# State-space stage of a hybrid block: eight passes over the groups, a loop of six replaced by straight-line code

## The chip, the cores and the metric

The kernel runs on one core of a Trainium2 chip. The metric is the device time of one execution in microseconds. The engines named here are TensorE (PE for its matmuls, PEld for its weight loads, which one sequencer issues together), VectorE (DVE), ScalarE (ACT), GpSimd (POOL) and the queue that issues all transfers (SP). A q behind an engine's name stands for its sequencer.

## What is computed

Two layers on a float32 input of 2 x 512 tokens x 512 channels, each `x + A(norm(x)) + F(norm(x))`. In layer 0, A is attention with 32 heads and F a gated feed-forward net. In layer 1, F is a linear layer with LoRA and A is the state-space layer, which the change is about. Cut to what matters, with H = 128 heads of P = 64, G = 8 groups, N = 128:

```python
proj = x @ in_proj_w.T                       # gate 8192, x 8192, B 1024, C 1024, dt 128
xBC = silu(causal_conv4(xBC) + conv_b)       # 4 taps over the tokens, per channel
dA = softplus(dt + dt_bias) * A; cum = cumsum(dA)            # within a chunk
scores = (C_i . B_j) * exp(cum_i - cum_j) * dt_j   (j <= i)  # per head
y = scores @ x                                               # inside the chunk
state = exp(cum_last) * state + sum_j dt_j exp(cum_last - cum_j) x_j B_j^T
y += C * exp(cum) @ previous_state + D * x                   # D per head
g = y * silu(gate); g = g * rsqrt(mean(g*g per group) + eps) * norm_w
out = g @ out_w.T
```

## The kernel before

The kernel runs in stages: first norm, projections, attention with the first feed-forward net, its down projection, the state-space stage (`emit_ssm`), and the output stage (`emit_out`). The engines are programmed one by one and are kept together by semaphores; the order on each is written out by hand.

The state-space stage makes eight passes, one for each group of 16 heads. A pass has 16 steps: 2 units of 8 heads x 8 chunks of 128 tokens. Two kinds of work are interleaved on TensorE. One is the input projection of weight tiles, two tiles of PSUM in turn: a tile is 24 matmuls of 128x512 (`product`, lines 145 to 147, three matmuls for one product because each float32 operand is split in two parts). The other is the step itself: transposes of x (line 1329), the chunk's state (line 1352), and the outputs (lines 1368 and 1373). A list `ENTRIES` of 20 entries gives the order of the tiles of a group (B, C, four-by-four gates and x tiles, "turn B", the transposes of line 1317, and "products", the matmuls C·B of line 1312), and `AT` gives the step in which each is made. The list runs ahead: a pass g begins with entry 12 of its own group and ends with entry 11 of group g + 1.

So around the start of a pass TensorE does this: in step 14, "turn B" (line 1317), for which the buffer must be free, that is, DVE's convolution of an earlier x tile done (`slot_free`, line 1298; the convolution is three multiply-adds, line 1579, one for each tap, and its scalar operand is a column of a table, addressed by the group). Then the tile of gate 3; step 15's outputs; "products" (line 1312); and the transposes of the next pass's step 0 (line 1329). Then the next pass begins with tile x4 (line 145), whose buffer must be free from gate 3: ACT must have run the silu of line 1457, the last thing that ACT computes in a pass but for a split of weights. Ahead of it stand the exponential of line 1485 and two loads of activation tables.

The body of a pass is one function for each queue, `body(g, last)`, called through `passes`: pass 0 with the number 0, the passes 1 to 6 as a loop on the engine in which g is a register, and pass 7 with the number 7 and `last` true. Where g is a register, the value of each wait and each address that depends on the group is computed by the queue before the instruction; where g is a number, it stands in the instruction. In the last pass the tiles of the next group are missing; five tiles for the output stage are made instead.

```python
def after(eng, sem, value):
    if not isinstance(value, int) or value > 0:
        eng.wait_ge(sem, value)
```

The output stage has a function `passes` of its own, with the same loop; the change leaves it alone.

Of the kernel before, what the change touches and what calls it, by code (L numbers as in the profile page):

```python
# [38 lines left out]
H, HP, N, G = 128, 64, 128, 8  # L39
# [934 lines left out]
def emit_ssm(nc, c, w, xhi, xlo, feed, tile_done, dt_feed, dt_tile):  # L974
# [14 lines left out]
    with ExitStack() as ctx:  # L989
# [173 lines left out]
            return s // NC * (NC - 2) + min(max(s % NC - 1, 0), NC - 2)  # L1163

        def passes(eng, body):
            body(0, False)
            with eng.Fori(1, G - 1) as g:
                body(g, False)
            body(G - 1, True)

        @block.sync
        def _(sp):
# [61 lines left out]
            def body(g, last):  # L1234
# [26 lines left out]
                if not last:  # L1261
                    sp.wait_ge(y_done, g * NS + NS)
                    parameters(g + 1, 1)
            passes(sp, body)
            base_out(NPRE - 1)
            squares_out(G - 1, 0)
# [9 lines left out]
        def _(pe):  # L1276
# [125 lines left out]
            def body(g, last):  # L1402
                for s in range(NS):
# [10 lines left out]
                    if s == NS - 1 and not last:  # L1414
                        turn(g + 1, 0)
            passes(pe, body)
            pe.wait_ge(sqs_done, G * NS)
            pe.wait_ge(var_done, G * 2 - 1)
# [3 lines left out]
        def _(act):  # L1422
# [102 lines left out]
            def body(g, last):  # L1525
                for s in range(NS):
# [32 lines left out]
                    for r in tiles[1:]:  # L1559
                        high(r)  # L1560
            passes(act, body)
            copy_pre(NPRE - 1)
            square(G - 1, NS - 2)
# [543 lines left out]
```

## Time and profile before

| | |
|---|---|
| median of 3 runs | 2196.46 us (2194.44 to 2196.7) |
| profiled execution, its time | 2195.66 us |
| its span, first to last instruction | 2193.7 us |
| mean granted TensorE clock | 0.988 |
| busy: PE, DVE, ACT, POOL | 2099.9, 1468.0, 1350.8, 858.8 us |
| instructions | 37066 |
| state-space stage, from the first transposes of line 1329 to the start of the output stage | about 590 to 1806 us |

A busy PE is one whose matmuls overlap: a 128x512 matmul is shown with 0.39 us and the next one starts 0.23 us later. An idle stretch of an engine stands in square brackets behind the instruction that ended it, with what released it; "issue" is said where the engine waited for nothing that the profile shows. The clock is given as a share of full speed.

### The profile page before, as it was taken

How to read it: one execution, taken by the hardware profiler on the slowest of the kernel's cores; microseconds unless marked ns; L12 is line 12 of the kernel's file. 1: busy time of each engine (PE TensorE's matmuls, PEld its weight loads, DVE VectorE, ACT ScalarE, POOL GpSimd, SP SyncE). 2: the span in 40 equal slices, each digit the busy share in tenths (PEclk: the TensorE clock that was granted, in tenths of full speed). 3: DMA queues.
4: the chain of work that ended last, by engine and by line, in shares of the span. 5: the costliest groups of instructions: out<-in, count | busy, mean ns of one | idle time of the engine just before them, and what ended most of it. 6: DMA issues, size and time to landing. Idle time of an engine off the chain costs nothing. (4 is left out here: it accounts for less than half of the span.)

```text
span 2193.7 us, 37066 instructions
## 1 busy us (share of the span) xinstructions
PE 2099.9 (96%) x12040; PEld 1555.3 (71%) x12040; DVE 1468.0 (67%) x1813; ACT 1350.8 (62%) x2382; POOL 858.8 (39%) x758
## 2 busy tenths in 40 slices
PE   6899999998999999999999999999999978999998
PEld 4644444576877777777777777777777756888886
DVE  4466666385578778678687786777787655555555
ACT  2255555435588878787887878788887853332232
POOL 1011111130266757567575665666576570000000
PEclk9999999999999999999999999999999988999999
DMA  3522222232445455444454454454454547444462
GB/s 133 175 83 71 77 68 63 82 131 74 123 159 170 150 152 166 144 158 157 152 163 157 149 164 155 144 178 146 141 182 144 165 165 273 140 143 137 140 215 77
DMA packets 184055, 310.81 MB, mean 142 GB/s; under 512 B 20512, under 2 KB 96800, under 8 KB 183744
## 3 DMA queue, kind: packets, MB, share of 16 engines
q1 hardware_dynamic: 183872, 308.53, 45.5%
q8 instruction: 96, 1.57, 0.3%
q14 instruction: 87, 0.71, 0.1%
HBM read 252.52 MB, written 55.68 MB: 140 GB/s over the span
## 5 line engine op out<-in xcount | busy, mean ns | idle before, releaser
L145 PE MATMUL ssm_pp<-xhi,ssm_lo 128*128 128x512 f32 x1192 | 481.4, 404 | 20.6 <-issue 8.6
L147 PE MATMUL ssm_pp<-xhi,ssm_hi 128*128 128x512 f32 x1192 | 467.5, 392 | 0.0
L146 PE MATMUL ssm_pp<-xlo,ssm_hi 128*128 128x512 f32 x1192 | 467.4, 392 | 0.0
L1478 ACT ACTIVATE ssm_sct<-ssm_cumb,ssm_gpar 128x128 f32<-128x128 f32 x1024 | 313.0, 390 | 56.6 <-DMA ssm_cumb<-dt_sums 30.5
L145 PEld LDWEIGHTS ssm_pp<-xhi,ssm_lo 128*128 128x128 f32 x1192 | 224.9, 189 | 85.9 <-issue 35.5
L137 POOL TENSOR_TENSOR ssm_lo<-ssm_raw,ssm_hi 128x512 fp32r<-128x512 f32 x149 | 243.7, 1641 | 91.6 <-ACT ssm_hi L126 91.6
L1579 DVE SCALAR_TENSOR_TENSOR ssm_xc<-ssm_pp,vectors,ssm_xc 128x1022 f32<-128x1022 f32 (+2 forms) x192 | 245.2, 1277 | 45.8 <-ACT ssm_xc L1437 30.8
L147 PEld LDWEIGHTS ssm_pp<-xhi,ssm_hi 128*128 128x128 f32 x1192 | 225.1, 189 | 48.5
L1614 DVE TENSOR_TENSOR ssm_sct<-ssm_sct,ssm_cbm 128x1024 f32<-128x1024 f32 x128 | 230.2, 1798 | 38.6 <-ACT ssm_sct L1485 28.6
L146 PEld LDWEIGHTS ssm_pp<-xlo,ssm_hi 128*128 128x128 f32 x1192 | 225.2, 189 | 42.9
L1746 POOL TENSOR_TENSOR ssm_go<-ssm_t,ssm_gt 128x512 f32<-128x512 f32 x128 | 165.1, 1290 | 194.4 <-DVE ssm_t L1650 194.4
L724 ACT ACTIVATE att_pt<-att_keys 128x512 f32<-128x512 f32 x256 | 143.8, 594 | 135.8 <-PE att_keys L614 135.6
L1912 ACT ACTIVATE out_g_hi<-out_gs 128x1024 fp32r<-128x1024 f32 x64 | 67.9, 1061 | 252.4 <-PE out_ps L147 246.2
L145 PE MATMUL out_ps<-out_g_hi,out_lo 128*128 128x512 f32 x512 | 203.2, 397 | 1.2 <-DVE out_lo L139 1.2
L146 PE MATMUL out_ps<-out_g_lo,out_hi 128*128 128x512 f32 x512 | 203.1, 397 | 0.0
L147 PE MATMUL out_ps<-out_g_hi,out_hi 128*128 128x512 f32 x512 | 203.1, 397 | 0.0
L334 DVE TENSOR_REDUCE stk_mx<-att_rows 128x2 f32<-128x1024 f32 x112 | 137.3, 1226 | 90.0 <-PE att_rows L324 90.0
L1626 DVE TENSOR_TENSOR ssm_xp<-ssm_turn,ssm_gpar 128x512 f32<-128x512 f32 x128 | 87.8, 686 | 160.0 <-PE ssm_turn L1329 160.0
L137 POOL TENSOR_TENSOR ffn_lo<-ffn_raw,ffn_hi 128x512 fp32r<-128x512 f32 x33 | 42.9, 1300 | 374.4 <-ACT ffn_hi L126 374.4
L1373 PE MATMUL ssm_py<-ssm_sct,ssm_xp 128*64 128x128 f32 x2048 | 185.4, 275 | 0.0
L1948 DVE TENSOR_TENSOR out_g_lo<-out_gs,out_g_hi 128x1024 fp32r<-128x1024 f32 x64 | 78.4, 1226 | 158.2 <-ACT out_g_hi L1912 158.2
L1723 POOL TENSOR_TENSOR ssm_xw<-ssm_xp,ssm_gpar 128x512 f32<-128x512 f32 x96 | 121.6, 1266 | 124.4 <-DVE ssm_xp L1626 115.1
(224 smaller groups left out, 3988.7 us busy)
## 6 DMA issues: line engine op xcount, KB each, us to landing
ssm_cumb<-dt_sums SPq DMA_DIRECT2D x96, 1024.0 KB, 6.0
ssm_raw<-w SPq DMA_DIRECT2D x149, 256.0 KB, 5.6
gated<-ssm_go SPq DMA_DIRECT2D x128, 256.0 KB, 4.7
out_graw<-gated SPq DMA_DIRECT2D x64, 512.0 KB, 4.1
out_raw<-w SPq DMA_DIRECT2D x65, 256.0 KB, 2.7
ssm_cumb<-dt_sums SPq DMA_DIRECT2D x32, 512.0 KB, 4.0
ffn_raw<-w SPq DMA_DIRECT2D x37, 256.0 KB, 2.8
stk_qs<-qk_parts SPq DMA_DIRECT2D x96, 64.0 KB, 2.3
```

The source lines that it names most:

```text
L137: i = dve.tensor_tensor(lo, src, hi, ALU.subtract)
L145: pe.matmul(out, wlo, xhi, start=start, stop=False)
L146: pe.matmul(out, whi, xlo, start=False, stop=False)
L147: return pe.matmul(out, whi, xhi, start=False, stop=stop)
L334: dve.tensor_reduce(mx[:, :, u], rows[:, u % deep, :, :], AX.X, ALU.max).then_inc(self.max_done, 1)
L724: act.activation(pt[:, kt % 2, PAIRED[u % HQ], :], keys[:, u % 2, :], ACT.Exp).then_inc(exp_done, 1)
L1373: mm = pe.matmul(p_y[r * HP:(r + 1) * HP, s % 2, ct, :], xp[:, s % 2, h * HP:(h + 1) * HP], sct[:, s % 2, h, :], start=(ch == 0), stop=True)
L1478: i = act.activation(sct[:, s % 2, h, :], cumb[:, s % 2, 0, h, :], ACT.Relu, scale=-1.0, bias=gpar[:, unit, 0, s % NTOK, h:h + 1])
L1579: i = dve.scalar_tensor_tensor(dst[:, :, sh:L], pp[:, e % 2, :, 0:L - sh], col(conv_col(g, e) + tap), dst[:, :, sh:L], ALU.mult, ALU.add)
L1614: dve.tensor_tensor(sct[:, s % 2, :, :], sct[:, s % 2, :, :], cbm[:, s % NTOK, :].unsqueeze(1).broadcast_to([P, HU, CS]), ALU.mult).then_i ...
L1723: pool.tensor_tensor(by_head(xw[:, s % 2, :]), by_head(xp[:, s % 2, :]), heads(2, s), ALU.mult).then_inc(xw_done, 1)
L1746: pool.tensor_tensor(go[:, s % 2, :, :], t2[:, s % 2, :, :], gt[:, s // NTOK, :, t * CS:(t + 1) * CS], ALU.mult).then_inc(g_done, 1)
```

## The change

The function `passes` of the state-space stage calls the body eight times with numbers. There is no loop left in this stage on any of the five queues. The bodies, their order, their waits and their transfers stay as they are.

```diff
         def passes(eng, body):
-            body(0, False)
-            with eng.Fori(1, G - 1) as g:
-                body(g, False)
-            body(G - 1, True)
+            for g in range(G):
+                body(g, g == G - 1)
```

## Rows read from the trace of the kernel before

**Rows 1.** The page's first part: busy time, share and instructions.

```profile
PE 2099.9 (96%) x12040; PEld 1555.3 (71%) x12040; DVE 1468.0 (67%) x1813; ACT 1350.8 (62%) x2382; POOL 858.8 (39%) x758
```

**Rows 2.** Passes 0 to 6: us; busy PE, PEld, DVE, ACT, POOL; clock; DMA share; GB/s.

```profile
590.48:740.42 149.94, 149.60 (x998) 117.90 (x997) 116.44 (x147) 123.68 (x230) 93.82 (x80) 1.00 0.50 158
740.42:893.17 152.75, 150.76 (x1002) 118.06 (x1001) 117.71 (x151) 124.22 (x227) 99.31 (x86) 1.00 0.52 158
893.17:1048.70 155.53, 152.28 (x1002) 119.18 (x1001) 118.07 (x151) 124.40 (x227) 98.56 (x86) 0.99 0.49 155
1048.70:1202.20 153.50, 150.78 (x1002) 118.07 (x1001) 118.19 (x151) 124.42 (x227) 98.52 (x86) 1.00 0.50 157
1202.20:1356.02 153.82, 150.76 (x1002) 118.07 (x1001) 118.18 (x151) 124.39 (x227) 98.48 (x86) 1.00 0.51 157
1356.02:1511.95 155.93, 152.40 (x1003) 119.24 (x1001) 118.20 (x151) 124.42 (x227) 98.45 (x86) 0.99 0.50 154
1511.95:1665.62 153.67, 150.75 (x1002) 118.06 (x1001) 118.23 (x151) 124.40 (x227) 98.47 (x86) 1.00 0.52 157
```

**Rows 3.** Waits of PE from 590 to 1666: total us, times, longest.

```profile
PE ssm_pp L145 <- issue: 8.6, 3, 3.1
PE ssm_pp L145 <- ACT ssm_gt L1457: 6.3, 3, 2.5
PE ssm_pp L1317 <- DVE ssm_xc L1579: 2.6, 6, 0.4
```

**Rows 4.** Time line of PE, first matmul of passes 1, 3, 5, 7.

```profile
742.59 0.49 PE L145 MATMUL ssm_pp<-xhi,ssm_lo 128*128 128x512 f32 x1 [1.57 <-ACT ssm_gt L1457]
...
1051.59 0.49 PE L145 MATMUL ssm_pp<-xhi,ssm_lo 128*128 128x512 f32 x1 [2.29 <-ACT ssm_gt L1457]
...
1359.73 0.49 PE L145 MATMUL ssm_pp<-xhi,ssm_lo 128*128 128x512 f32 x1 [3.11 <-issue]
...
1667.79 0.50 PE L145 MATMUL ssm_pp<-xhi,ssm_lo 128*128 128x512 f32 x1 [1.56 <-ACT ssm_gt L1457]
```

**Rows 5.** Line 1167 on PE's sequencer (ns min/median/max): all; pass 3; loop's end.

```profile
L1167 PEldq COMPARE_BRANCH  x6: 83/4345/4890, 891.7 to 1664.2; - x6
...
L1167 PEldq COMPARE_BRANCH  x1: 4072/4072/4072, 1047.3 to 1047.3; - x1
...
L1167 PEldq COMPARE_BRANCH  x1: 83/83/83, 1664.2 to 1664.2; - x1
```

**Rows 6.** Time line of ACT: the gate at passes 1, 3, 7.

```profile
741.44 1.02 ACT L1457 ACTIVATE ssm_gt<-ssm_pp 128x1024 f32<-128x1024 f32 x1
...
1049.79 1.02 ACT L1457 ACTIVATE ssm_gt<-ssm_pp 128x1024 f32<-128x1024 f32 x1
...
1666.71 1.02 ACT L1457 ACTIVATE ssm_gt<-ssm_pp 128x1024 f32<-128x1024 f32 x1
```

**Rows 7.** Stretches of 3.40 us behind the starts of passes 2, 3, 5.

```profile
896.59:899.99 3.40, 3.40 (x8) 2.73 (x9) 2.50 (x5) 3.38 (x11) 1.14 (x1) 0.52 0.03 7
1051.59:1054.99 3.40, 3.40 (x15) 2.81 (x16) 2.20 (x4) 3.40 (x11) 1.69 (x2) 1.00 0.03 7
1359.73:1363.13 3.40, 3.40 (x10) 2.71 (x11) 2.62 (x5) 3.38 (x10) 0.88 (x2) 0.64 0.06 19
```

**Rows 8.** Line 1167 on other sequencers: POOL's branches; DVE at pass 3.

```profile
L1167 POOLq COMPARE_BRANCH  x6: 40/45/50, 895.5 to 1667.9; - x6
...
L1167 DVEq COMPARE_BRANCH  x1: 72/72/72, 1049.6 to 1049.6; - x1
...
L1167 DVEq FUSED_REGOPS  x1: 63/63/63, 1052.6 to 1052.6; - x1
```

**Rows 9.** Time line of DVE: one convolution in pass 0, in pass 2.

```profile
726.19 3.90 DVE L1579 SCALAR_TENSOR_TENSOR ssm_xc<-ssm_pp,vectors,ssm_xc 128x1022 f32<-128x1022 f32 x3
...
1034.26 4.11 DVE L1579 SCALAR_TENSOR_TENSOR ssm_xc<-ssm_pp,vectors,ssm_xc 128x1022 f32<-128x1022 f32 x3
```

**Rows 10.** Stretch at the state-space stage's end.

```profile
1801.00:1821.00 20.00, 7.31 (x17) 4.46 (x18) 3.27 (x5) 2.99 (x4) 0.99 (x2) 0.50 0.50 177
```

## Prediction

> **What bounds the kernel now.** I read the page first: TensorE is busy for 2099.9 us of the span of 2193.7 [rows 1], so what shortens the kernel has to shorten TensorE's own chain. The change touches one stage alone, so the next view is that stage cut at the first transpose of each group's first step (line 1329), one stretch for each of the seven passes that project a whole group [rows 2]. Three things are to be seen. TensorE is busy all but 0.3 to 3.5 us of each; DVE (118 us), ACT (124 us) and POOL (99 us) have slack in about 153. Pass 0, which is written out already, takes 149.94; pass 1, the first of the loop, takes 152.75. And passes 2 to 6, which run the very same instructions as pass 1, take 153.50 to 155.93. They differ from pass 1 in one thing: each is entered by the loop's jump back, while pass 1 is entered from the written-out pass 0.
>
> The waits of TensorE in this stage [rows 3] say where time can be lost at all: the matmuls of line 145 wait 8.6 us for "issue" and 6.3 us for ACT's gate (line 1457), three times each, and the transposes of line 1317 wait 2.6 us, six times, for DVE's convolution. Six boundaries and six passes, so both patterns come once per pass. The time lines around the boundaries show the first: TensorE ends its transposes and stands for 1.57 us at the start of pass 1 and 1.56 at that of pass 7, but 2.29 to 3.11 at the five jumps back (two of them stand in [rows 4]). The sequencer's own rows say why: the compare-and-branch of the loop on TensorE's queue takes a median of 4345 ns over six, 83 ns where the loop is left and no jump is taken, and 4072 ns at the start of pass 3 [rows 5]. That one begins at 1047.3 and so ends at 1051.3, and the first matmul starts at 1051.59, 0.25 us after it; the ACT gate it is said to wait for had ended by 1049.79 + 1.02 = 1050.81 [rows 6]. So at the jumps the branch comes last, and at the starts of passes 1 and 7 the gate does (742.46 against 742.59, 1667.73 against 1667.79).
>
> **The change, part by part.** It removes the loop of six on each of the five queues and writes its body six times. Order, waits, tiles and transfers stay; what goes is the jump, and the register arithmetic by which each wait and each address in the loop is computed.
>
> *The five jumps back.* They are priced by rows of the same instructions without a jump: passes 2 to 6 sum to 155.53 + 153.50 + 153.82 + 155.93 + 153.67 = 772.45 us; five times pass 1 is 763.75. Difference: 8.70 us [rows 2]. It can be made up a second way. The idle time at line 145 in six boundaries is 8.6 + 6.3 = 14.9 us, of which 6 x 1.57 = 9.4 is the gate's and stays; 5.5 us is left to the branch [rows 3, 4]. The other 3.2 us is TensorE's clock: in the 3.40 us behind the start of pass 2 the granted clock is 0.52, behind that of pass 5 it is 0.64, behind that of pass 3 it is 1.00 [rows 7]. [...] The two passes with the lower clock are the ones that are longer than pass 1 by 2.8 and 3.2 us, against 0.8 to 1.1 for the others, so a fall of the clock costs some 1.6 us beside the idle time that comes before it. It fell behind an idle stretch of 3.11 us and did not behind one of 2.29 [rows 4, 7], nor behind the 1.57 of pass 1, whose clock is 1.00 throughout [rows 2]. When the jump has gone, the next thing to be late is the gate on ACT, and the stretch is 1.57 us, as at the starts of passes 1 and 7. I take the whole 8.70. Its lower end: the 1.57 us stays, and if the clock fell behind two of the boundaries all the same, 3.2 us of it would be kept, 5.5 gained.
>
> [...]
>
> *The other queues' jumps.* The branch takes 45 ns on POOL and, at the start of pass 3, 72 on DVE, but DVE's next loop instruction, the register operation at the head, starts at 1052.6, 2.9 us after its branch at 1049.6 [rows 8]. TensorE does not see it: all intervals between its steps behind the first one are as long in pass 1 as in passes 2 to 6, which is what the 5.5 + 3.2 = 8.7 shows. Worth nothing; without that cover it would be up to 5 x 2.9 us, but those microseconds are already inside the 8.70 if they count at all.
>
> *Register arithmetic in front of DVE's convolution.* The three multiply-adds of one tile take 3.90 us in pass 0 and 4.11 in the loop [rows 9]: each of the two that follow has a register operation ahead of it that nothing covers. At the tile before "turn B" TensorE waits for their end, 2.6 us in six passes [rows 3], and not at all in pass 0. Behind this wait ACT's chain (copy of B, two silus, lags, exponential, gate) starts from line 1317 itself and moves with it, so the time is not lost again at the boundary: in pass 0, whose tail is written out, the stretch at line 145 is 1.57 as well. Worth 6 x 0.43 = 2.6 us. Bounds: nothing, if something else is late there by as much; 2.6, since no more is waited.
>
> *Register arithmetic around the gate.* Where the tail is written out the gate ends 742.46 - 740.42 = 2.04 us behind the start of the pass's first transposes, from the loop's tail 1050.81 - 1048.70 = 2.11. From the gate's end to the matmul it is 0.13 us at the loop's head (742.46 to 742.59) and 0.06 at a written-out one (1667.73 to 1667.79) [rows 4, 6]. So 0.07 twice at five boundaries and once at two: 0.8 by parts, but measured against pass 1, which has one of the two already, 0.07 x 7 = 0.5 us. Bounds 0 and 0.5.
>
> *SP, DMA and instruction loading.* In the loop SP computes each address; written out it issues sooner. No wait of TensorE in these passes ends at a transfer [rows 3], so this is worth nothing. Straight-line code has to be brought in from memory once, as pass 0 and pass 7 are now: in pass 0 TensorE stands 0.3 us in 149.94 with 998 matmuls [rows 2], so loading it costs nothing that shows. ACT, DVE and the other queues are much sparser.
>
> Sum: 8.7 + 2.6 + 0.5 = 11.8 us. Against the profiled execution: span 2193.7 - 11.8 = 2181.9, time 2195.66 - 11.8 = 2183.9. The median of the runs, 2196.46, is 0.8 above the profiled execution, and less the same sum it is 2184.7. I forecast between them, 2184.3.
>
> **The rivals.** *Only the jumps pay.* If line 1317 still waits, or the clock falls behind a boundary or two, 2.6 to 3.2 us are missing: about 2187. For it: the wait at line 1317 has another part than the 0.21 us by which DVE's three operations are longer, and I price it only by pass 0. Against: pass 0 has both terms together already.
>
> *The jump is not what holds TensorE's queue.* The long branch could be the sequencer waiting for room in its queue, full of matmuls, and written out it would be held at the same place. Then the jumps are worth only branches of 83 ns, 5 x 0.08 = 0.4 us, and with 2.6 and 0.5 the time is 2195.66 - 3.5 = 2192.2, no change that can be told. [...] Against it: 83 ns for the branch that is not taken, at the same place with the same queue, and a matmul that starts 0.25 us behind the end of the taken one.
>
> *Slower: loading that isn't covered.* The body is now new code in every pass, and a queue that runs up to code that has not come stands as TensorE does at the jump. One such stop costs TensorE 8.70 / 5 = 1.74 us by the rows. The gain is used up at 11.8 / 1.74 = 7 stops, slower by 4.4 us begins at some 9 or 10, two in each pass; three in each of six would give 2184.3 + 18 x 1.74 = 2215.6. Against it: pass 0 and pass 7 are such code, with no stop in pass 0.
>
> *The stage's end.* At the change to the next stage the clock is 0.50 from 1801 to 1821 [rows 10]. When this begins some 12 us earlier, it may be shorter or longer; by as much as one fall of the clock costs above, some 1.6 us and rarely twice that, it is 2181 or 2187.
>
> **How the numbers follow.** As summed: 0.70, 2184.3, with a range of its own of 2182 to 2186.5. Only the jumps, or a longer low clock at the end: 0.17, about 2187. A shorter one at the end or more gained from registers: 0.07, about 2181. The jump is not the cause: 0.04, 2192.2. Uncovered loading: 0.02, above 2196. Range 2180.7 to 2188.7, which takes in the first three and the spread of 2.3 us between the runs of before. About 0.2% (4.4 us) is what a measurement of this kernel can tell from no change: faster 0.94, same 0.04, slower 0.02.
>
> **What the profile of the changed kernel would show.** No compare-and-branch at the line of the passes. Seven boundaries with TensorE idle for 1.5 us at line 145, released by ACT's gate, and the clock 1.00 behind each. No wait at line 1317 and 3.90 us for three convolution steps in every pass. Passes 1 to 6 of 152.3 us. The forecast is wrong if TensorE stands for microseconds inside a pass with "issue" as the cause, if the boundaries still take 2.3 us or more, or if the clock falls behind 1.5 us of idling.

## The result, and the profile after

The changed kernel takes 2182.62 us, the median of four runs (2181.03 to 2184.44), against 2196.58 us before (four runs, 2194.44 to 2199.99). The ratio is 0.9934, with a 95% interval of 0.9919 to 0.9948: faster by 0.66%, a small gain, but clear of the noise. Forecast were 2184.3 us, 2180.7 to 2188.7, with a chance of 0.94 for faster. Its profiled execution took 2182.51 us with a span of 2180.8, 12.9 less than before; 11.8 were forecast.

The first part of its page, which answers to [rows 1]. TensorE does the same 12040 matmuls in 4.5 us less busy time:

```profile
PE 2095.4 (96%) x12040; PEld 1550.8 (71%) x12040; DVE 1464.5 (67%) x1813; ACT 1351.0 (62%) x2382; POOL 866.1 (40%) x758
```

The stretches of its passes 0 to 6, with the columns of [rows 2]:

```profile
590.48:740.38 149.90, 149.57 (x999) 117.86 (x997) 116.42 (x147) 123.74 (x230) 93.84 (x80) 1.00 0.52 158
740.38:892.64 152.26, 150.77 (x1002) 118.02 (x1001) 117.38 (x151) 124.31 (x227) 99.58 (x86) 1.00 0.50 158
892.64:1044.90 152.26, 150.77 (x1002) 118.02 (x1001) 117.37 (x151) 124.31 (x227) 99.59 (x86) 1.00 0.49 158
1044.90:1197.17 152.27, 150.78 (x1002) 118.02 (x1001) 117.36 (x151) 124.35 (x227) 99.53 (x86) 1.00 0.50 158
1197.17:1349.44 152.27, 150.78 (x1003) 118.01 (x1002) 117.36 (x151) 124.35 (x227) 99.59 (x86) 1.00 0.51 158
1349.44:1501.69 152.25, 150.76 (x1002) 118.02 (x1001) 117.39 (x151) 124.41 (x227) 99.65 (x86) 1.00 0.51 158
1501.69:1653.95 152.26, 150.77 (x1002) 118.03 (x1001) 117.35 (x151) 124.43 (x227) 99.57 (x86) 1.00 0.50 158
```

The six passes that were the loop are now equal to 0.02 us, at 152.25 to 152.27, where they were 152.75 to 155.93 [rows 2]. Forecast were 152.3. Together they are 913.6 us instead of 925.2.

The waits of TensorE from 590 to 1654, as in [rows 3]; then its first matmul of pass 3, ACT's gate ahead of it, and DVE's convolution of one tile, as in [rows 4, 6, 9]:

```profile
PE ssm_pp L145 <- ACT ssm_gt L1455: 8.9, 6, 1.5
PE ssm_pp L145 <- DVE ssm_xc L1577: 0.3, 1, 0.3
```

```profile
1046.99 0.50 PE L145 MATMUL ssm_pp<-xhi,ssm_lo 128*128 128x512 f32 x1 [1.49 <-ACT ssm_gt L1455]
...
1045.91 1.02 ACT L1455 ACTIVATE ssm_gt<-ssm_pp 128x1024 f32<-128x1024 f32 x1
...
1020.78 3.90 DVE L1577 SCALAR_TENSOR_TENSOR ssm_xc<-ssm_pp,vectors,ssm_xc 128x1022 f32<-128x1022 f32 x3
```

The wait with "issue" as its cause is gone, and so is the one at the transposes of "turn B". The 0.3 us in the second line stand in pass 0, and before the change they stood there as well. What is left at each boundary is 1.49 us, and its cause is the gate: it ends at 1045.91 + 1.02 = 1046.93, the matmul starts 0.06 us behind it. The convolution takes 3.88 to 3.91 us for each of the 80 tiles of the stage.

From the start of pass 7 to the end of the kernel 1.2 to 1.3 us more are gained, of which my terms hold only the 0.07 of one boundary: 2180.8 - 1653.95 = 526.85 us lie behind the start of pass 7 now, 2193.7 - 1665.62 = 528.08 before. The stretches in which the clock was low in pass 7, first of the kernel before and then of the changed one (with the stretch after it), and the stretch at the stage's end of the changed one, as in [rows 10]:

```profile
1753.20:1760.00 6.80, 5.26 (x33) 3.76 (x34) 5.18 (x9) 4.34 (x9) 6.72 (x6) 0.50 0.51 192
```

```profile
1742.90:1746.30 3.40, 3.40 (x18) 1.90 (x20) 1.78 (x3) 2.69 (x4) 3.40 (x4) 0.52 0.88 281
1746.30:1749.70 3.40, 3.40 (x32) 2.84 (x28) 3.40 (x6) 2.17 (x8) 3.32 (x3) 1.00 0.31 100
...
1787.00:1807.00 20.00, 5.98 (x14) 3.40 (x15) 3.02 (x5) 2.89 (x4) 1.38 (x3) 0.50 0.48 167
```

Pass 7 ran at a granted clock of 0.50 for 6.8 us before and for 3.4 now; in both traces that is where TensorE waits 3.5 us for POOL (line 1723, now 1721). The low stretch at the stage's end is as long as it was, 20.5 us in both. The shorter low clock makes half of the 1.3 us: TensorE is busy for 123.69 us with the 858 matmuls from the start of pass 7 to 1784, and was for 124.34 with the same 858 up to 1796. The rest is spread over waits and the output stage in pieces of 0.3 us and less, and what made it is not shown.

### The profile page after: what moved, and what is told of

The parts are those of the page before. It is cut to its first block and busy times, and to the rows that moved or that the text cites. A ratio compares the mean times of both kernels' runs of the same rounds, so it can differ in the third digit from the quotient of the medians.

```text
span 2180.8 us, 34271 instructions
## 1 busy us (share of the span) xinstructions
PE 2095.4 (96%) x12040; PEld 1550.8 (71%) x12040; DVE 1464.5 (67%) x1813; ACT 1351.0 (62%) x2382; POOL 866.1 (40%) x758
## 5 line engine op out<-in xcount | busy, mean ns | idle before, releaser
L145 PE MATMUL ssm_pp<-xhi,ssm_lo 128*128 128x512 f32 x1192 | 479.9, 403 | 14.5 <-ACT ssm_gt L1455 10.7
L1721 POOL TENSOR_TENSOR ssm_xw<-ssm_xp,ssm_gpar 128x512 f32<-128x512 f32 x96 | 128.2, 1335 | 119.4 <-DVE ssm_xp L1624 119.4
```

What stands on the lines that cost most here:

```text
L145: pe.matmul(out, wlo, xhi, start=start, stop=False)
L1721: pool.tensor_tensor(by_head(xw[:, s % 2, :]), by_head(xp[:, s % 2, :]), heads(2, s), ALU.mult).then_inc(xw_done, 1)
```

## The experiments

Three questions: is it the jump on TensorE's queue or those of the others; is the long branch the wait for the code at its target; and is the gate what holds the boundary once the jump has gone? In each, "idle" is TensorE's idle time ahead of the first matmul of line 145 in a pass. The kernel before was run beside each set of experiments; its medians were 2199.5 us beside those of the first four diffs, 2197.7 beside those with DVE's queue alone looped, with the early gate (two) and with the output stage, 2197.9 beside the other two. Each ratio goes by the runs beside it; most expectations start from 2196.5.

### TensorE's queue alone keeps its loop

```diff
+        def looped(eng, body):
+            body(0, False)
+            with eng.Fori(1, G - 1) as g:
+                body(g, False)
+            body(G - 1, True)
...
-            passes(pe, body)
+            looped(pe, body)
```

> TensorE's queue alone keeps the loop of six; SP, ACT, DVE and POOL are written out. My theory (the jump back on TensorE's queue is what costs, by 1.74 us each; the other queues' jumps are covered): the compare-and-branch takes 4.1 to 4.9 us again, the five boundaries behind a jump stand for 2.3 to 3.1 us, 8.7 us come back: 2182.6 + 8.7 = about 2191, with three convolution steps at 3.90 us and next to no wait at "turn B". Rival (the stops of the other queues behind their jumps, 3 us on DVE, 3.6 on ACT, make a part of it): 2183 to 2188.

2196.33 us, median of ten runs (2191.5 to 2200.16); ratio to before 0.9982 (0.9967 to 0.9997). Its branch, its waits from 590 to 1671, and two stretches, behind the starts of pass 3 (idle 2.07 us) and pass 4 (idle 2.52):

```profile
L1171 PEldq COMPARE_BRANCH  x6: 82/4405/4590, 895.0 to 1669.4; - x6
```

```profile
PE ssm_pp L145 <- issue: 10.9, 4, 2.8
PE ssm_pp L145 <- ACT ssm_gt L1461: 3.6, 2, 2.1
```

```profile
1055.71:1059.11 3.40, 3.40 (x11) 2.69 (x10) 0.07 (x1) 3.38 (x8) 3.32 (x4) 0.63 0.93 289
1209.30:1212.70 3.40, 3.40 (x16) 2.79 (x17) 0.93 (x4) 3.38 (x11) 3.40 (x4) 1.00 0.79 219
```

The branch is long again and the loss is back, whole: with one queue looped of five, the medians are 3.2 us apart, and 3.1 were forecast for the register terms. By the interval it may be 0.7 to 7 us, so the times alone leave room for a small part of the other queues' jumps; the reverse, below, closes it. The size was missed, 2191 against 2196. Passes 2 to 6 take 155.17, 154.45, 153.27, 156.43 and 155.08 us, in all 774.4; five passes of 152.26 are 761.3, so the jumps cost 13.1 and not 8.7. The clock fell behind four of the five here, behind two of five in the profile before. The idle time alone is as before: of 14.5 us in six boundaries 1.57 belong to pass 1, and 12.9 less 5 x 1.49 is 5.5. The 1.74 us of my sum was a mean over an execution in which the clock had fallen seldom. (The times of this run also hold something that is not the jumps': its stage starts at 594.20 us and not at 590.48, see the run with DVE's queue.)

### The reverse: TensorE's queue written out, the other four looped

```diff
-            passes(sp, body)      # and act, dve, pool
+            looped(sp, body)      # and act, dve, pool
```

> The reverse: TensorE's queue is written out, the other four loop. My theory: all seven boundaries stand for 1.6 us, the wait at "turn B" of 0.43 us stays in six passes (convolution 4.11 us): 2196.5 - 8.7 - 0.3 = about 2187.5. Rival (the other queues' jumps make a part): 2190 to 2195.

2187.35 us (2186.49 to 2188.67); ratio 0.9946 (0.9929 to 0.9962). Its waits:

```profile
PE ssm_pp L145 <- ACT ssm_gt L1461: 9.3, 6, 1.6
PE ssm_pp L1321 <- DVE ssm_xc L1583: 2.6, 6, 0.4
```

As forecast: no "issue" at a boundary, every boundary at 1.5 to 1.6, "turn B" at 2.6 us. Passes 1, 2 and 6 take 152.69, 152.81 and 152.84 us, and all six, from 741.41 to 1658.08, take 916.67: 3.1 us more than in the changed kernel (913.57), which is the size of the register terms, with four queues jumping. That the time itself hits 2187.5 is partly luck: the kernel before took 2199.5 beside it and not 2196.5, so 12 us were gained on it and not 9, and against the changed kernel it is 4.7 us more and not 3.1.

### The loop stays, the branch is announced

```diff
-            with eng.Fori(1, G - 1) as g:
+            with nc.Fori(1, G - 1, engines=bass.OrderedEngineSet([eng.engine]), hint_back_edge=True) as g:
```

The kernel before, with its loops on all five queues, and at the top of each iteration a hint for the branch that closes the loop.

> [...] If the long branch is the wait for the head's code: the branch on TensorE's queue falls from 4.3 us to some 0.2 us, passes 2 to 6 take 152.8 us as pass 1 does, and the time is 2196.5 - 8.7 = about 2187.8; the register terms (3.1 us) stay. Rival (the sequencer waits for room in its queue, or the branch itself is slow): the branch stays at 4 us and the time at 2196.

2188.34 us (2186.55 to 2190.85); ratio 0.9952 (0.9939 to 0.9965). The hint and the branch on TensorE's queue, and the waits:

```profile
L1167 PEldq BRANCH_PREFETCH_HINT  x6: 36/36/50, 738.2 to 1502.8; - x6
...
L1167 PEldq COMPARE_BRANCH  x6: 88/346/387, 891.0 to 1655.2; - x6
```

```profile
PE ssm_pp L145 <- ACT ssm_gt L1457: 9.8, 6, 1.7
PE ssm_pp L1317 <- DVE ssm_xc L1579: 2.6, 6, 0.4
```

The same taken branches, at the same place (1.44 us ahead of the transposes, with and without the hint), take 0.35 us instead of 4.3, and passes 1, 2 and 6 take 152.77, 152.84 and 152.84 us, where 152.8 was forecast. Only the hint is new.

What the branch waits for stands in the traces as well. The page lists two DMA queues of kind "instruction". Of one of them, q8, the kernel before moves 96 packets of 16 KB, and this is what it and the other moved during the branch at pass 3 (1047.3 to 1051.3 us):

```profile
q14 instruction: 3, 0.02, 2.1%
q8 instruction: 1, 0.02, 1.4%
```

So it is at all five jumps, and at the jumps of the three other runs without a hint that loop TensorE's queue, 17 in all: one packet of q8 starts 1.4 to 2.4 us behind the start of the branch, and has landed 1.3 to 1.6 us ahead of its end. With TensorE's queue alone looped q14 moves nothing during four of the five long branches, and q8 moves its packet in each, so it is q8's that the branch waits for. During the branches of 0.34 to 0.39 us with the hint there is none, and none at the branch that leaves the loop. By these packets, the hint and the short jump below, the 4 us are the wait for the code at the loop's head. Of what their last 1.3 to 1.6 us consist, when the packet has landed, is not shown. Nor is what the hint does about that code: in each of the passes that a jump enters q8 moves 9 packets with the hint and 10 without it, against 8 in each of the changed kernel's passes 0 to 6.

### A jump whose target is near

```diff
                     if s == NS - 1 and not last:
                         turn(g + 1, 0)
+                if not last:
+                    with pe.Fori(0, 2):
+                        pe.wait_ge(x_done, g * NCV + 2)
```

> The changed kernel, with a loop of two iterations on TensorE's queue alone at the end of each of the first seven passes, where the jump back was; its body is one wait on a semaphore that has long been reached. The jump's target is right behind, in code that is loaded. If the code of the target is what the long branch waits for: a taken branch of 0.2 us, covered by the matmuls in the queue, and the time stays at 2182.6 (at most 1 us more). Rival (room in the queue, which is as full here as there): a taken branch of 4 us and some 7 x 1.7 = 12 us more, 2194.

2183.03 us (2182.01 to 2187.73); ratio 0.9926 (0.9899 to 0.9952). The branches, seven taken and seven not, and the wait at the boundary:

```profile
L1415 PEldq COMPARE_BRANCH  x14: 76/142/219, 744.9 to 1658.8; - x14
```

```profile
PE ssm_pp L145 <- ACT ssm_gt L1458: 8.9, 6, 1.5
```

A taken branch between the same matmuls takes 0.21 to 0.22 us when its target has just run, one that is not taken 0.08. The queue's fill makes no long branch, no packet of q8 comes in during any of the fourteen, and the kernel takes what the changed one takes.

In the kernel before the five taken branches have 4.1 to 4.9 us, with one packet of q8 in each.

### DVE's queue alone keeps its loop

```diff
-            passes(dve, body)
+            looped(dve, body)
```

> DVE's queue alone keeps the loop of six. My theory: DVE's jumps are covered, its register operations are what TensorE waits for at "turn B": three convolution steps take 4.11 us, six waits of 0.4 us, boundaries as written out (1.49 us): passes 1 to 6 of 152.7 instead of 152.3, span 2.6 us more than the changed kernel's, about 2183.4. Rival: the wait at "turn B" is TensorE's own register work: passes of 152.3 and no wait.

One execution: 2188.51 us, span 2186.8. Its waits from 590 to 1670, and passes 1 and 2:

```profile
PE ssm_pp L145 <- ACT ssm_gt L1461: 10.4, 7, 1.5
PE ssm_pp L1321 <- DVE ssm_xc L1583: 2.6, 6, 0.4
```

```profile
744.34:897.04 152.70, 150.78 (x1002) 118.00 (x1001) 117.45 (x151) 124.29 (x227) 99.57 (x86) 1.00 0.50 158
897.04:1049.74 152.70, 150.78 (x1002) 118.01 (x1001) 117.94 (x151) 124.29 (x227) 98.67 (x86) 1.00 0.50 158
```

Within the passes it is what was forecast: 152.70, the wait at "turn B" and nothing else. The whole time was missed by 5 us, 3.9 of them ahead of the stage (the first transposes of pass 0 start at 594.42, in the changed kernel at 590.48), where the programs are alike. That is TensorE's clock again. The stretch from 72 us of this trace, and the same place in the changed kernel's:

```profile
72.00:75.40 3.40, 3.24 (x8) 2.59 (x9) 1.93 (x3) 1.54 (x2) 0.00 (x0) 0.50 1.04 413
```

```profile
71.00:74.40 3.40, 3.18 (x14) 2.66 (x15) 1.63 (x3) 1.55 (x2) 0.00 (x0) 1.00 1.03 412
```

Ahead of the stage TensorE is busy for 552.73 us with 2624 matmuls here and for 547.50 with the same 2624 there. In the twelve traces of this document the stage starts anywhere from 589.4 to 596.4 us. So a single time is no measure of 2.6 us; the passes are.

### The gate ahead of the exponential, written out and looped

```diff
+                    for e in SILU_BEHIND.get(s, ()):
+                        if not last:
+                            silu(g, e)
                     if behind(g, s, 1, last):
                         decays(*behind(g, s, 1, last))
                     for e in paired(s, last):
                         first_tap(g, e)
-                    for e in SILU_BEHIND.get(s, ()):
-                        if not last:
-                            silu(g, e)
```

> The changed kernel, and ACT runs the silu of gate 3 (the last of a pass) ahead of the exponential and not behind it; the work is the same, and one pair of table loads fewer in each pass. My theory (in the written-out kernel only this gate holds TensorE at the boundary): the seven idle stretches of 1.49 us go, 7 x 1.49 = 10.4 us: 2182.6 - 10.4 = about 2172. Rival (something else is late by as much there, a fetch of code or DVE's mask): 2180 or more.

2172.18 us (2171.39 to 2174.43); ratio to the kernel before 0.9881 (0.9854 to 0.9909). The only wait of TensorE that is left from 590 to 1670, and pass 1:

```profile
PE ssm_pp L145 <- DVE ssm_xc L1577: 0.3, 1, 0.3
```

```profile
741.09:891.57 150.48, 150.48 (x1002) 117.99 (x1001) 117.83 (x151) 121.66 (x225) 99.62 (x86) 1.00 0.51 160
```

TensorE is busy for all of 150.48 us. So nothing stood behind the gate, neither code nor DVE's mask. (By the medians this is 2182.62 - 2172.18 = 10.4 us, from two sets of runs; 10.4 was forecast.)

> The kernel before, with its loops, and the same order on ACT. My theory (the jump and the gate are waited for side by side, and the jump ends last): the idle stretches of 1.57 us at the starts of passes 1 and 7 go, the five behind a jump stay at 2.3 to 3.1 us, since the branch ends when it did: some 3 us gained, 2196.5 - 3 = 2193.5; the gap between looped and written out grows from 12 to some 20 us. Rival (the two add up): 10 us gained, 2186.

2193.12 us (2191.75 to 2200.84); ratio 0.9987 (0.9972 to 1.0003). Its waits:

```profile
PE ssm_pp L145 <- issue: 13.6, 5, 3.1
PE ssm_pp L1317 <- DVE ssm_xc L1579: 2.6, 6, 0.4
```

The same edit that is worth 10.4 us in straight-line code gains too little in the loop to be told from nothing: the medians are 4.6 us apart, but the interval takes in 1. All five boundaries behind a jump name "issue" now and stand for 13.6 / 5 = 2.7 us on the mean, as in [rows 4]. Jump and gate were waited for side by side, and the jump ended last.

### Hints and early gate; three jumps fewer

The loop with hints and the early gate, the diffs of both as above:

> The kernel before with its loops, the branch hints of the third experiment and the early gate of the fifth. If the head's code is what a jump waits for and nothing else hides behind it: a branch of 0.35 us, covered, no idle time at any boundary; only the register term of 2.6 us at "turn B" divides it from the written-out kernel with the early gate (2172.2): about 2175, with a program of less than half the code. Rival (some of the jump was hidden behind the gate's 1.5 us and comes out now): 2178 to 2182.

2175.01 us (2174.33 to 2176.91); ratio 0.9899 (0.9880 to 0.9918). Its waits, and pass 1:

```profile
PE ssm_pp L1317 <- DVE ssm_xc L1579: 2.5, 6, 0.4
PE ssm_pp L145 <- DVE ssm_xc L1579: 0.3, 1, 0.3
```

```profile
741.05:892.16 151.11, 150.55 (x1002) 117.98 (x1001) 118.18 (x151) 121.55 (x225) 99.41 (x86) 1.00 0.51 159
```

No idle time at a boundary, though the gate's wait hides nothing of a jump there any more. The loop as such costs 2.8 us against the best kernel, its register work at "turn B" for the most part.

Two passes in each iteration:

```diff
-            with eng.Fori(1, G - 1) as g:
-                body(g, False)
+            with eng.Fori(0, G // 2 - 1) as k:
+                body(k * 2 + 1, False)
+                body(k * 2 + 2, False)
```

> The kernel before, with three iterations of two passes on all five queues in place of six of one: two jumps back and not five, the register work as before. My theory (a fixed price for each jump): the idle stretches of 2.3 us and more stand at passes 3 and 5 alone, the others are 1.57, and 3 x 1.74 = 5.2 us are gained (more where the clock falls behind more than two of the five in the kernel before): 2197 - 5.2 = about 2192. Rival (a longer body costs more per jump, or the gain is not per jump): 2196 or more.

2194.69 us (2191.79 to 2197.74); ratio 0.9982 (0.9969 to 0.9995). Passes 2, 3, 5 and 6, and the 6.80 us behind the start of pass 5:

```profile
897.06:1049.89 152.83, 150.77 (x1002) 118.02 (x1001) 117.58 (x151) 124.29 (x227) 99.24 (x86) 1.00 0.50 157
1049.89:1203.49 153.60, 150.77 (x1002) 118.03 (x1001) 117.88 (x151) 124.43 (x227) 98.50 (x86) 1.00 0.51 157
1356.34:1513.41 157.07, 153.60 (x1002) 120.06 (x1001) 117.90 (x151) 124.37 (x227) 98.58 (x86) 0.98 0.50 154
1513.41:1666.26 152.85, 150.78 (x1002) 118.03 (x1001) 117.61 (x151) 124.40 (x227) 99.31 (x86) 1.00 0.52 157
1359.40:1366.20 6.80, 6.20 (x15) 4.87 (x16) 2.35 (x5) 5.71 (x12) 4.12 (x5) 0.51 0.42 130
```

The loss stands at the two jumps that are left, passes 3 and 5, and nowhere else: 1, 2, 4 and 6 take 152.74 to 152.85 us. But it is no fixed price: 0.8 us at one and 4.2 at the other, where the clock stayed low for 6.8 us. The medians differ by 3.2 us and not by 5.2; the interval, 1.1 to 6.8 us, takes in both, so it is the passes and not the times that speak against a fixed price.

### The output stage written out too

In `emit_out` the same edit, and `isinstance(g, int) and not last` becomes `isinstance(g, int) and g == 0`.

> The changed kernel with the loop of the output stage written out as well. There a taken branch on TensorE's queue takes 0.21 us, with a body that is a fifth as long. My theory (a short body's head is still loaded at the jump): nothing to gain, 2182.6 within 1 us, since no idle time stands behind these jumps. Rival (each loop costs): 2 to 9 us less.

2184.09 us, the median of five runs (2181.72 to 2187.04); ratio 0.9934 (0.9913 to 0.9956), the changed kernel's own. That is 1.5 us above the changed kernel and so outside the 1 us of the expectation, but the runs scatter by more. In the loop that was written out TensorE's queue has some 400 instructions in an iteration, against 2,100 in the state-space stage, and its taken branches have 0.21 to 0.23 us in the changed kernel's trace. No gain shows where the branch is short, and none was lost that could be told.

## Why the prediction was right

**The five jumps (8.7 us).** Right in mechanism and place, and in size for the execution that it was read from: the passes show it gone, and the busy time of TensorE in passes 2 and 5 [rows 2], 152.28 and 152.40 us against 150.76, gives the clock's 3.2 us once more. The rival that the queue's fill held the branch fell with the hint, with the short loop and with the packets. The other queues' branches take 40 to 72 ns. A taken branch on TensorE's queue took 0.21 us where its target had just run, and 4.1 to 4.9 at the five jumps, where a packet of code came in during each. The next thing to be late was the gate on ACT, as named, and moving it took its 1.5 us away. As a price for other executions 8.7 is too low: the one with TensorE's queue alone looped lost 13.1 at the same five jumps.

**The convolution's registers (2.6 us).** Right: no operation of 4.11 us is left and no wait in any pass; with DVE's queue alone looped the wait came back as it was, and with TensorE's alone looped it didn't. The wait is 0.43 us and the three operations are longer by 0.21 only. All of it goes with DVE's loop, but of what the other half consists is not shown.

**The registers around the gate (0.5 us).** 1.49 us instead of the 1.56 of before at all seven boundaries, 7 x 0.07.

**Straight-line loading (nothing).** Right: q8 moves 8 packets of 16 KB in each of the six passes, and they are equal to 0.02 us, with no idle time but the gate's. The rival on the slower side did not come.

**The stage's end.** The low clock there is 20.5 us long in both traces: the shift of 12 us changed nothing.

**What was mis-sized.** The three terms sum to 11.8, and up to the start of pass 7 the trace has 1665.62 - 1653.95 = 11.7. The span gained 12.9, the medians 14.0. Half of the 1.3 us more in the span is a low clock in pass 7 of 3.4 us instead of 6.8; I had looked for this at the stage's end and not in the pass. The medians differ by 1.1 us more, and over all its 50 runs the kernel before has a median of 2198.3 us and not 2196.5. From there the gain is nearer 16 us than 12. So that the forecast of 2184.3 came within 1.7 us of 2182.62 is in part luck: its start was too low by 2 us and its gain too small by some 3.5. What is known of this difference is its kind: in 46 of these runs the mean granted clock is on record, and the eight with 0.984 took 2201.2 to 2205.7 us, the ten with 0.988 took 2194.4 to 2198.4. The longer runs are those in which the clock was low for longer. Where in them it fell is open, since the kernel before has one trace: behind the jumps it is likely, by the 13.1 us above, and ahead of the stage it happens in every kernel. The kernel before spreads over 14 us (2191.7 to 2205.7), the changed one and its two near copies (the short loop, the output stage written out) over 6.7 in 13 runs.

## What to carry to other kernels

The loop on TensorE's queue with the long body (2,100 instructions; with 400 the branch took 0.21 us) paid at each jump back a wait for the code of the loop's head, 4.1 to 4.9 us in the kernel before, of which what its queue and the next wait covered was free. Look for a compare-and-branch of microseconds at the loop's line, and for an idle stretch that ends 0.25 us behind it, whatever releaser is named. A branch hint (0.35 us) or straight-line code (no branch) removed it alike, and straight-line code also removed register operations, which showed here only where an engine's end is waited for. Compare a loop's passes with the one that is entered by falling through: that comparison lies in the trace already, and up to the last pass it priced the change to 0.1 us for this execution. It did not price the others, in which the clock fell more often. And ask what is late by nearly as much: the gate that half hid the jump was worth another 10.4 us, and in the loop it was worth next to nothing.

## What the runs showed of the hardware beyond that

How long TensorE stands idle does not alone say whether its clock falls: it fell behind 2.07 us and not behind 2.52 in one execution (first experiment), and in the looped kernel with the early gate not behind one of 3.07:

```profile
1511.57 0.49 PE L145 MATMUL ssm_pp<-xhi,ssm_lo 128*128 128x512 f32 x1 [3.07 <-issue]
...
1511.00:1514.40 3.40, 2.83 (x12) 2.36 (x13) 2.00 (x4) 3.09 (x8) 1.47 (x2) 1.00 0.03 7
```

Behind the 1.49 us of the changed kernel it never fell, in seven boundaries, nor in the fourteen of the two near copies. The same jump so costs from 0.8 to 4.2 us, while the branch itself varies by 1 us. That makes the looped kernels' times scatter, beside what every kernel has ahead of the stage.
